# Layer 2's gated attention: columns ordered by sequence and position, the moving average as one Toeplitz matrix per channel

### What is the reference?

```python
x = x + _L2_attn_ref(_layernorm(x, axis=-1), ...)

def _L2_attn_ref(x, ...):
    residual = x
    xn = layernorm(x) * ln_w + ln_b
    v = silu(xn @ Wv.T + bv)                       # 256 wide
    # moving average over positions, one kernel of 64 taps per channel
    p = sigmoid(delta); q = 1.0 - p * sigmoid(alpha)      # 16 per channel
    kern = einsum('dnl,dn->dl', p * beta * exp(arange(L) * log(q)), gamma / sqrt(16))
    mx = silu(causal_convolution(xn, kern) + xn * omega)
    base = mx @ Wmx.T + bmx                        # 640 wide: u, z, r (256), hx
    u, z, r, hx = sigmoid(base[:D]), silu(z part), silu(r part), base[-D:]
    q, k = z * qk_gamma + qk_beta                  # two scalings of z
    attn = 0.5 * (1 + erf((q @ k.T / L + rotary_bias - mu) / (sigma * sqrt(2))))
    h = silu(hx + ((attn @ v) * r) @ Wh.T + bh)
    return residual + u * (h - residual)
```

### What was edited?

The coefficients are now made during the norm of layer 1's feed-forward (`EmaKernel`): small exponentials and logarithms on ScalarE, in its order between the groups of the norm, and the products and the sum on GpSimd. They are stored in DRAM reversed, with 63 zeros behind, and read back as overlapping windows: two loads, each with 64 partitions of 128 channels by 64 elements. So every channel has its 64 x 64 Toeplitz matrix on chip, twice. The first norm of layer 2's attention writes its result in column order s * 64 + l. The moving average turns the normed values by 32 transposes, multiplies each channel's matrix with its 32 columns in each half of the partitions, and turns the result back with a matrix that also flips the positions. The gated stage then reads columns that lie side by side; only the last addition to x goes back to the old order. The bias of the values is added through three bfloat16 pieces against ones, and is the first matmul of each bank.

```diff
...
-def layer_norm(k, src, dst, tag, gain=None, bias=None, add_to=None, add=None):
+def layer_norm(k, src, dst, tag, gain=None, bias=None, add_to=None, add=None, final=None, side=None):
...
+                if side is not None:
+                    side.act_sigmoids(act)
                 square(0)
                 square(1)
-                with act.Fori(0, G - 2) as g:
+                if side is not None:
+                    side.act_log(act)
+                rstd(0)
+                square(2)
+                if side is not None:
+                    side.act_powers(act)
+                with act.Fori(1, G - 2) as g:
                     rstd(g)
                     square(g + 2)
                 rstd(G - 2)
...
-                    if gain is None:
+                    if final is not None:
+                        by_row = lambda a: a[:, c].rearrange("p (l s) -> p l s", s=S)
+                        nc.vector.tensor_tensor(final(g), by_row(dst), by_row(k.ps), ALU.mult).then_inc(scaled, 1)
+                    elif gain is None:
...
+            if side is not None:
+                @block.sync
+                def _(sp):
+                    side.sync(sp)
+                @block.gpsimd
+                def _(pool):
+                    side.pool(pool)
...
+def l1_ffn(k, ema):
+    layer_norm(k, k.x, k.h, "l1f_ln", side=ema)
+    windows = ema.load()
...
+    windows.finish()
...
+class EmaKernel:
...
+        self.rows = nc.dram_tensor("l2k_rows", (D, 2 * S - 1), F32, kind="Internal").ap()
+        self.toeplitz = stack.enter_context(nc.sbuf_tensor("l2k_toeplitz", [128, D, S], F32))
...
+    def act_sigmoids(self, act):
+        nc, ch = self.k.nc, Chain(act, self.act_step)
+        both = self.small[:, 0:2]
+        ch.link(nc.scalar.activation(both, self.k.w("l2a_delta_alpha").rearrange("p (a n) -> p a n", a=2), ACT.Exp, scale=-1.0))
+        ch.link(nc.scalar.activation(both, both, ACT.Ln, bias=1.0))
+        nc.scalar.activation(both, both, ACT.Exp, scale=-1.0).then_inc(self.rates_in, 1)
+    def act_log(self, act):
+        act.wait_ge(self.rates_in, count(2))
+        self.k.nc.scalar.activation(self.small[:, 2], self.small[:, 2], ACT.Ln, scale=-1.0, bias=1.0).then_inc(self.rates_in, 1)
+    def act_powers(self, act):
+        act.wait_ge(self.powers_in, count(1))
+        self.k.nc.scalar.activation(self.powers[:, :, :], self.powers[:, :, :], ACT.Exp).then_inc(self.powers_out, 1)
+    def pool(self, pool):
+        k, nc, ch = self.k, self.k.nc, Chain(pool, self.pool_step)
+        p, a, lq, cf = (self.small[:, i] for i in range(4))
+        wide = lambda v: v.unsqueeze(2).broadcast_to([D, self.N, S])
+        pool.wait_ge(self.rates_in, count(1))
+        nc.gpsimd.tensor_tensor(lq, p, a, ALU.mult).then_inc(self.rates_in, 1)
+        ch.link(nc.gpsimd.tensor_tensor(cf, p, k.w("l2a_beta"), ALU.mult))
+        ch.link(nc.gpsimd.tensor_tensor(cf, cf, k.w("l2a_gamma"), ALU.mult))
+        ch.link(nc.gpsimd.tensor_scalar(cf, cf, float(self.N) ** -0.5, None, ALU.mult))
+        ch.link(nc.gpsimd.memset(self.kernel[:, S:2 * S - 1], 0.0))
+        pool.wait_ge(self.rates_in, count(3))
+        nc.gpsimd.tensor_tensor(self.powers[:, :, :], wide(lq), k.w("c_back").unsqueeze(1).broadcast_to([D, self.N, S]),
+                                ALU.mult).then_inc(self.powers_in, 1)
+        pool.wait_ge(self.powers_out, count(1))
+        ch.link(nc.gpsimd.tensor_tensor(self.powers[:, :, :], self.powers[:, :, :], wide(cf), ALU.mult))
+        n = self.N
+        while n > 1:
+            n //= 2
+            ch.link(nc.gpsimd.tensor_tensor(self.kernel[:, 0:S] if n == 1 else self.powers[:, 0:n], self.powers[:, 0] if n == 1 else
+                                            self.powers[:, 0:n], self.powers[:, 1] if n == 1 else self.powers[:, n:2 * n], ALU.add))
+        nc.gpsimd.tensor_tensor(self.kernel[:, S - 1:S], self.kernel[:, S - 1:S], k.w("l2a_omega"), ALU.add).then_inc(self.made, 1)
+    def sync(self, sp):
+        sp.wait_ge(self.made, count(1))
+        self.k.nc.sync.dma_start(self.rows, self.kernel[:, :]).then_inc(self.kept, 16)
+        sp.wait_ge(self.kept, count(16))
+    def load(self):
+        windows = bass.AP(self.rows.tensor, 0, [[1, S], [2 * S - 1, D], [1, S]])
+        return Load(self.k, [(f"l2k_toeplitz{i}", self.toeplitz[i * S:i * S + S], windows) for i in range(2)])
...
+def l2_attn(k, toeplitz):
...
-        layer_norm(k, k.h, xn, "l2a_ln2", gain=k.w("l2a_ln_w"), bias=k.w("l2a_ln_b"))
+        per = GW // S
+        layer_norm(k, k.x, k.h, "l2a_ln", final=lambda g: hs[:, :].rearrange("p (s l) -> p l s", l=S)[:, bass.ds(g * per, per), :])
+        layer_norm(k, hs, xn, "l2a_ln2", gain=k.w("l2a_ln_w"), bias=k.w("l2a_ln_b"))
...
+            turned = st.sb("l2e_turned", [128, D, T // 128])
+            averaged = k.h[:, :].rearrange("p (t d) -> p t d", d=D)
+            NT, CH = T // 128, GW // (T // 128)
             with st.block() as block:
+                @block.tensor
+                def _(pe):
+                    def turn(g):
+                        for t in range(TPG):
+                            m = nc.tensor.transpose(k.bank(g)[:, t * 128:t * 128 + 128],
+                                                    xn[:, g * GW + t * 128:g * GW + t * 128 + 128], k.w("c_ident"))
+                        m.then_inc(t_mm, 1)
+                    for g in range(G - 1):
+                        turn(g)
+                    pe.wait_ge(bias_in, count(1))
+                    nc.tensor.matmul(k.bank(G - 1, S), rot[:, 2], rot[:, 0, 0:S]).then_inc(bias_mm, 1)
+                    pe.wait_ge(bias_out, count(1))
+                    turn(G - 1)
+                    pe.wait_ge(t_sb, count(G))
+                    for i in range(G // 2):
+                        for c in range(CH):
+                            for half in range(2):
+                                for s2 in range(2):
+                                    b = i + G // 2 * (half ^ s2)
+                                    f = slice(64 * s2, 64 * s2 + 64)
+                                    m = nc.tensor.matmul(k.bank(b)[f, c * NT:c * NT + NT], toeplitz[f, b * CH + c, :],
+                                                         turned[f, b * CH + c, :], tile_position=(64 * s2, 64 * s2))
+                        m.then_inc(c_mm, 1)
+                    pe.wait_ge(c_sb, count(G))
+                    for g in range(G):
+                        for t in range(TPG):
+                            m = nc.tensor.matmul(k.bank(g)[:, t * 128:t * 128 + 128], averaged[:, g * TPG + t, :], k.w("c_flip"))
+                        m.then_inc(b_mm, 1)
...
+                def take_turned(copy, g):
+                    return copy(turned[:, :, g * TPG:g * TPG + TPG].rearrange("p d t -> p t d"),
+                                k.bank(g).rearrange("p (t d) -> p t d", d=D))
+                def take_averaged(copy, b):
+                    return copy(averaged[:, :, b * CH:b * CH + CH], k.bank(b).rearrange("p (c t) -> p t c", t=NT))
...
+                    nc.scalar.preload_act_table(ACT.Silu)
+                    for g in range(0, G, 2):
+                        act.wait_ge(t_mm, count(g + 1))
+                        take_turned(nc.scalar.copy, g).then_inc(t_sb, 1)
+                    for i in range(G // 2):
+                        act.wait_ge(c_mm, count(i + 1))
+                        take_averaged(nc.scalar.copy, i).then_inc(c_sb, 1)
                     for g in range(G):
+                        act.wait_ge(b_mm, count(g + 1))
                         nc.scalar.activation(mx[:, g * GW:g * GW + GW], k.bank(g), ACT.Silu)
...
+                    dve.wait_ge(t_mm, count(2))
+                    take_turned(nc.vector.tensor_copy, 1).then_inc(t_sb, 1)
...
+                    nc.vector.tensor_scalar(bias[:, :], k.bank(G - 1, S), -MU, 1.0 / SIGMA, ALU.add, ALU.mult).then_inc(bias_out, 1)
+                    for g in range(3, G, 2):
+                        dve.wait_ge(t_mm, count(g + 1))
+                        take_turned(nc.vector.tensor_copy, g).then_inc(t_sb, 1)
+                    for i in range(G // 2):
+                        dve.wait_ge(c_mm, count(i + 1))
+                        take_averaged(nc.vector.tensor_copy, i + G // 2).then_inc(c_sb, 1)
...
+            xg = st.sb("l2a_xn_group", [D, GW])
+            ones = st.sb("l2a_ones", [96, 128], BF16)
+            vbias = st.sb("l2a_value_bias", [96, 2, 2 * D], BF16)
+            vpiece = st.sb("l2a_value_bias_piece", [1, 2 * D], BF16)
...
-            mg = lambda g: mx[:, :].rearrange("p (l s) -> p s l", s=S)[:, bass.ds(g * (GW // S), GW // S), :]
-            of_group = lambda a, g: a[:, :].rearrange("p (l s) -> p s l", s=S)[:, bass.ds(g * (GW // S), GW // S), :]
+            vrest = hh[0:1, :].rearrange("p (c d) -> p c d", c=2)
+            of_group = lambda a, g: a[:, bass.ds(g * GW, GW)]
```

(127 more changed lines are left out.)

### What did one profiled run look like?

The page is one execution under the profiler, slowest core; times in us unless marked ns, Lnnn a source line. Parts: engine busy times, 40 slices in busy tenths (PEclk is TensorE's granted clock), DMA queues, the critical chain, the costliest instruction groups (busy, mean ns, idle before and its releaser), DMA issues. The chain is left out here.

```text
span 2809.3 us, 43578 instructions
## 1 busy us (share of the span) xinstructions
PE 2336.1 (83%) x14882; PEld 1239.3 (44%) x14882; DVE 1717.1 (61%) x2188; ACT 1094.0 (39%) x1811; POOL 405.2 (14%) x342
## 2 busy tenths in 40 slices
PE   6987977795667879996788879999877866899999
PEld 3654334333443334443666544444344344444444
DVE  4976158766973487354999735555556167645555
ACT  4764453304552433344677622222432432322222
POOL 1430020012430000000455400000000020400000
PEclk7999989897997989797999979999977977899999
DMA  4000000074321200000000011111100000033332
GB/s 178 1 2 4 0 0 1 1 225 114 105 54 53 69 0 0 0 0 0 2 2 2 2 30 51 49 51 50 62 0 0 0 1 0 0 104 106 105 107 91
DMA packets 49819, 113.95 MB, mean 41 GB/s; under 512 B 6624, under 2 KB 6624, under 8 KB 48992
## 3 DMA queue, kind: packets, MB, share of 16 engines
q1 hardware_dynamic: 49696, 112.24, 12.9%
HBM read 92.81 MB, written 19.40 MB: 40 GB/s over the span
## 5 line engine op out<-in xcount | busy, mean ns | idle before, releaser
L833 PE MATMUL banks<-h_normed,weights_experts 128*128 (+1 forms) x512 | 264.3, 598 | 10.1 <-PEq L55 10.1
L836 PE MATMUL banks<-h_normed,weights_experts 128*128 (+1 forms) x512 | 263.2, 596 | 0.0
L913 DVE TENSOR_TENSOR l2f_multiplied<-l2f_activated,banks 128x512 f32<-128x512 f32 x128 | 87.9, 687 | 148.7 <-PE banks L836 148.7
L913 DVE TENSOR_TENSOR l3f_multiplied<-l3f_activated,banks 128x512 f32<-128x512 f32 x128 | 87.9, 686 | 146.7 <-PE banks L836 146.7
L869 ACT ACTIVATE l3f_activated<-banks 128x512 f32<-128x512 f32 x128 | 76.4, 597 | 258.9 <-PE banks L833 258.9
L869 ACT ACTIVATE l2f_activated<-banks 128x512 f32<-128x512 f32 x128 | 76.4, 597 | 258.9 <-PE banks L833 258.9
L127 PE MATMUL banks<-x_residual,weights_first 128*128 128x512 f32 (+1 forms) x192 | 120.4, 740 | 49.8 <-PEq L55 49.8
L833 PEld LDWEIGHTS banks<-h_normed,weights_experts 128*128 128x128 f32 x512 | 98.1, 192 | 133.2 <-issue 133.2
L836 PEld LDWEIGHTS banks<-h_normed,weights_experts 128*128 128x128 f32 x512 | 97.9, 191 | 124.0 <-issue 124.0
L316 POOL TENSOR_TENSOR l2x_probs<-l2x_probs,l2x_small 128x1024 f32<-128x1024 f32 x64 | 121.8, 1904 | 135.1 <-DVE l2x_small L580 135.1
L842 PE MATMUL banks<-l3f_hidden,weights_experts 128*128 128x512 f32 x256 | 131.5, 595 | 5.4 <-DVE l3f_hidden L920 5.4
(11 more groups left out here) (458 smaller groups left out, 4821.3 us busy)
## 6 DMA issues: line engine op xcount, KB each, us to landing
l3f_gates_spread<-l3f_gate_rows SPq DMA_DIRECT2D x128, 256.0 KB, 3.5
relative_scores<-l1r_rows SPq DMA_DIRECT2D x64, 256.0 KB, 3.9
l1x_rel<-relative_scores SPq DMA_DIRECT2D x64, 256.0 KB, 3.8
l2f_gates_spread<-l2f_gate_rows SPq DMA_DIRECT2D x64, 256.0 KB, 3.4
l1f_gates_spread<-l1f_gate_rows SPq DMA_DIRECT2D x64, 128.0 KB, 3.0
weights_shared<-packed_shared SPq DMA_DIRECT2D x1, 4255.0 KB, 22.9
weights_experts<-packed_l3f SPq DMA_DIRECT2D x1, 3472.0 KB, 11.2
weights_experts<-packed_l2f SPq DMA_DIRECT2D x1, 3076.0 KB, 29.6
```

What stands on the lines that cost most here:

```text
L833: m = nc.tensor.matmul(k.bank(i % 2), w1, hg)
L836: nc.tensor.matmul(k.bank(2 + i % 2), w3, hg).then_inc(rest_mm, 1)
L913: nc.vector.tensor_tensor(m1[:, i % 2], a[:, i % 2], k.bank(2 + i % 2), ALU.mult)\
```

### What were the times without the change?

| what | us |
| --- | --- |
| median of 3 runs (2815.3 to 2821.3) | 2818.95 |
| the profiled execution | 2811.04 |
| its span | 2809.3 |
| TensorE busy over the span | 2336.1 (83%) |
| VectorE busy | 1717.1 (61%) |
| ScalarE busy | 1094.0 (39%) |
| GpSimd busy | 405.2 (14%) |
| layer 1 feed-forward: its norm, about 829 to 853 | 24 |
| its routing, 853 to the first gate load at 885 | 32 |
| layer 2 attention: its two norms, about 962 to 1007 | 45 |
| the moving average, about 1007 to 1125.5 | 118.5 |
| the gated stage, 1125.5 to about 1295.5, last addition's end | 170 |

### What was predicted before the run?

In layer 2's attention the running sum was taken to bound first (VectorE and TensorE busy), then TensorE in the gated stage. Terms -68 - 40 + 13 = -95 us gave 2724 us, range 2685 to 2765.

### What happened to the run time?

Faster: a run takes 3.2% less time than it did.

The kernel with the change takes 2727.76 us (median of four runs, 2726.99 to 2728.76) against 2820.12 us before: a ratio of 0.9682, 95% interval 0.9668 to 0.9696. The profiled execution of after took 2727.23 us, with a span of 2725.3 us.

The account below looks back on a forecast made before the run.

Parts of the forecast that it names:

- The average: Layer 2's moving average: transposes, matrix products and flips replace 64 shifted multiply-adds; stage about 50 us, 68 us less.
- Turning: Moving average: 32 transposes at two passes each, 0.18 us per pass, 11 us for the set.
- The 256 products: Moving average: products of 64x64 by 32 columns, 512 passes at most 0.043 us each, about 22 us.
- The flip: Moving average: 32 flips at two passes each, 11 us for the set.
- The gated stage: Stage after the average: TensorE saves 50 us, gives back about 40, as the VectorE and ScalarE loop ends last.
- reading side by side: Gated stage: 80 passes over contiguous columns, 0.53 us instead of 0.91 us each, save 30 us.
- the bias: Gated stage: bias products of 25.9 us shrink to sixteen short ones, saving some 20 us.
- The added work: Layer 1's norm coefficients 3 us, barriers and strided norm writes 4, window loads ahead of the gates 6: +13 us.
- The other side: Window loads take over 130 us, first feed-forward gates wait about 100 us, ending at 2830 us; slower given 0.04.

### Why was the prediction right, and where its terms were off?

The forecast was 2724 us, and 2727.8 us were measured. The main cause of the gain is the one it named first: the moving average as matrix products takes 46.4 us where the shifted multiply-adds took 117.1. With the old average put back into the new kernel the time was 0.9912 of the kernel before, with the new one 0.9682.

That the total came within 4 us is in part luck. The profiled executions, whose stretches can be compared, lie 84 us apart where 95 were forecast, and what is missing is in the gated stage; the medians lie 92 apart because the profiled execution of before was 9 us faster than its median. The added work came out at its forecast by another mechanism than the one named.

**The average, -68 us forecast, -70.7 measured.** The sum held, its terms less so. Turning was priced at two passes for each transpose, 11 us; the trace has one, 5.9 us. The 256 products, 512 passes, were to take at most 22 us; they took 25.4. From 1037 to 1051 us, with TensorE busy for 14.00 of 14 us and a granted clock of 0.50, a pass cost 0.052 us; in the 5 us before, at a mean clock of 0.76, it cost 0.037. The flip, which turns the result back, took 9.1 us against 11.

**The gated stage, -40 us forecast, -28.9 measured.** This is the term that was mis-sized. The step was: TensorE saves 50 us of work and gives back about 40 of them, since the loop over VectorE and ScalarE ends last. It saved 52 us, and the loop does end last. But the prediction let the waiting be free. In each step after the first TensorE now waits for the weights of the attention, mostly 3.36 us; after that wait its clock is 0.50, and the products and the update behind it, which lie on the loop, take 6.7 us in place of the 3.9 that they take at full clock. So the step came to 17.05 us, where before it took 17.9 to 20.3. With the wait filled by matmuls that nobody reads, the step was 14.28 us and the stage 126.9 us, 45 us shorter than before: with the clock held, the stage gives the forecast 40 and some more. About 16 us of the gain are lost there.

The Trainium skill says, in "TensorE: Matmul & The Clock Gate", section "What's actually happening", that TensorE's clock is throttled by default and that activity releases it. The trace agrees for these steps: 0.50 behind the wait, 1.00 with the wait filled. It does not agree for the Toeplitz products, which had 0.50 with TensorE busy for 14.00 of 14 us.

**The parts of that term do not add.** The prediction gave 30 us to reading side by side and 20 to the bias. With the reads 64 columns apart put back alone, the time was 0.9680 of before, and with the old bias products put back alone 0.9700, against 0.9682 with neither. The step was then 15.7 us and, in most steps, 14.4 us, shorter than 17.05, and the gated stage 137.8 and 139.2 us, shorter than 143.0; in both profiled executions the stretches behind it, whose code is the same, took 5 us more. With one of the two savings TensorE already waits about half a microsecond in a step (0.48 and 0.58 us); the other only lengthens that wait, to 3.36 us, with the half clock behind it. The 28.9 us are made up of 10.1 at the start of the stage (18.6 to 8.5 us until VectorE has its first scores, as the values now come after the update and the resets), 18.0 in seven steps and 0.7 at the end.

**The added work, +13 us forecast, about +13.2 measured, for another reason.** The forecast was 3 us in the norm, 4 for barriers and strided writes and 6 for gates that wait behind the windows' transfers. No gate waited: with the window loads issued beside the routing, the first gate load started at 884.5 us, as before the change (885.1), with the same bytes ahead of it. What cost was the issue: SyncE took 12 us for the two loads, and all engines stood at the end of that block, so routing began 14.6 us after the norm and not 1.7. With the issue moved, the time was 2713.85 us, 0.9640 of before, 12 us better than the change itself by the ratios. Layer 1's norm paid nothing that can be seen (18.8 us to its last scaling, 20.7 before). The two norms of layer 2 became 3 us longer, 47.3 against 44.3; with the old average put back, where they write nothing strided, they took 45.5, so the strided writes explain at most part of it, and the rest stays open.

**The other side** that was named, first gates held for 100 us because the windows, as 16,384 short runs, take over 130 us, stayed far off: the loads had landed 16 and 29 us after their issue. No row gave the 130 us.

### What carries over to other kernels?

Before counting a saving of one engine, look at which wait it becomes: TensorE's time that turns into waiting on a loop may be paid twice, once as the wait and once as half the clock behind it, so two savings that each look right can be worth no more than one. Price a load by its issue as well as by its landing, and ask who stands at the barrier behind the issue; issue loads of many short runs in a stage where the issuing engine has nothing else to do.

### What did the runs show of the hardware?

- Two loads of 2 MB in runs of 256 bytes kept SyncE issuing for 12 us (0.63 and 11.37), where the 4.3 MB of the shared weights, in long rows, took 0.90 us to issue. They landed 16 and 29 us after their issue began, the shared weights after 23.6: the short runs cost issue time far more than transfer time. Both loads have the same shape, so the issue is not a fixed price per run; what the second one waited for is not shown.
- Seven more matmuls in each step, whose results nobody reads, made the gated stage 16 us and the kernel some 9 us faster.
- In the stage of the Toeplitz products TensorE was busy without a gap from 1037 to 1051 us and was granted 0.50. In the kernel before the clock fell without a gap: TensorE was busy for 13.00 of 13 us from 1153 to 1166 us, at 1.00, and for 4.00 of 4 from 1168 to 1172, at 0.50. So a gap is not the only thing that lowers it. What does was not isolated; products of 64 rows and of one row were running then, but with the one-row bias products put back into the new kernel, the clock was 1.00 from 1100 to 1112 us with such products among the work.
- Beside GpSimd's copies, of about 1.0 us each, an addition of two columns on VectorE took 0.96 us, and 0.15 in the kernel before. The Trainium skill's page "SBUF — State Buffer", section "SBUF: two separate sides", says that VectorE and GpSimd share a pair of ports, which one of the two holds for a whole instruction, as where a VectorE instruction with two inputs in SBUF meets a GpSimd instruction that reads SBUF. The run fits that; no run here isolates the port.
